# Causal attentions planned with other durations, their score maxima issued one product at a time

**Profile.** How to read it: one execution, slowest core, us unless ns; L and a number is a source line. 1 busy time by engine, 2 the same in 40 slices (tenths; PEclk the granted TensorE clock), 3 DMA queues, 4 the chain that set the end, 5 groups by cost and what they waited for, 6 DMA issues and landing times. The chain is left out here.

```text
span 1084.7 us, 16515 instructions
## 1 busy us (share of the span) xinstructions
PE 968.8 (89%) x5914; PEld 557.8 (51%) x5914; DVE 700.3 (65%) x1987; ACT 531.6 (49%) x1140; POOL 334.6 (31%) x464
## 2 busy tenths in 40 slices
PE   5999999889998888999999999999888989888795
PEld 2544454676444554433487544445546444445584
DVE  1667774587696976443323567777762688876685
ACT  3566666434788871121102557665443545555432
POOL 3311112233587871000002121112110346662432
PEclk8989999899798978999999889999989888999898
DMA  6000000100000200110000020000000000000001
GB/s 247 1 1 2 1 2 2 54 1 1 9 19 19 118 2 0 69 77 1 1 1 0 2 117 1 2 1 2 1 1 1 1 1 1 2 1 1 1 3 37
DMA packets 4325, 21.61 MB, mean 20 GB/s; under 512 B 377, under 2 KB 1657, under 8 KB 3220
## 3 DMA queue, kind: packets, MB, share of 16 engines
q1 hardware_dynamic: 4244, 20.55, 5.0%
HBM read 19.01 MB, written 1.05 MB: 18 GB/s over the span
## 5 line engine op out<-in xcount | busy, mean ns | idle before, releaser
L990 ACT ACTIVATE PB<-pair 128x1024 f32<-128x1024 f32 (+3 forms) x288 | 223.3, 812 | 138.3 <-PE pair L1746 137.1
L1250 DVE CUSTOM_DVE_ANT_0 junk<-bank,cst 128x128 bf16<-128x128 f32 (+3 forms) x384 | 171.0, 487 | 113.8 <-PE bank L1730 111.5
L822 POOL TENSOR_SCALAR_AFFINE_SELECT PB<-PB 128x256 f32<-128x256 f32 x192 | 79.1, 415 | 308.4 <-ACT PB L990 306.0
L1253 DVE TENSOR_REDUCE pmx<-bank 128x1 f32<-128x512 f32 x192 | 122.6, 685 | 48.1 <-PE bank L1730 47.4
L1730 PE MATMUL bank<-KO_r,QO_r 64*128 64x512 f32 (+3 forms) x576 | 143.2, 422 | 9.2 <-DVE A L1328 3.6
L1762 PE MATMUL pvb<-PB,V 128*32 128x512 f32 (+3 forms) x1152 | 123.7, 501 | 12.3 <-ACT PB L990 8.8
L1730 PEld LDWEIGHTS bank<-KO_r,QO_r 64*128 64x128 f32 x576 | 74.9, 193 | 107.8 <-DVE pmx L1250 40.2
L1742 PE MATMUL pair<-QO_r,KO_r 64*128 64x512 f32 (+3 forms) x576 | 116.6, 395 | 11.4 <-ACT PB L990 10.2
L828 POOL TENSOR_TENSOR parts_r<-y_f,parts_r 128x512 fp32r<-128x512 f32 x24 | 30.7, 1280 | 294.7 <-ACT parts_r L961 294.7
L1746 PE MATMUL pair<-ms,sel_r 64*128 64x512 f32 (+3 forms) x576 | 102.9, 349 | 0.0
L1061 ACT ACTIVATE KO<-pair,nm 128x128 f32<-128x128 f32 x256 | 90.2, 389 | 13.2 <-DVE nm L1473 13.0
(11 more groups left out here) (230 smaller groups left out, 1675.8 us busy)
## 6 DMA issues: line engine op xcount, KB each, us to landing
WF<-in_moe_gu SPq DMA_DIRECT2D x1, 3520.0 KB, 12.1
WA<-in_w_att SPq DMA_DIRECT2D x3, 1024.0 KB, 9.5
WF<-in_tern_w SPq DMA_DIRECT2D x1, 3072.0 KB, 11.8
V<-in_moe_d SPq DMA_DIRECT2D x1, 1792.0 KB, 7.4
xT<-in_xT SPq DMA_DIRECT2D x2, 512.0 KB, 5.9
X<-in_x SPq DMA_DIRECT2D x1, 1024.0 KB, 10.8
A<-in_rope SPq DMA_DIRECT2D x1, 1024.0 KB, 4.8
out<-X SPq DMA_DIRECT2D x2, 512.0 KB, 2.9
```

The costliest lines, as they stand in the source:

```text
L822: pool.affine_select(p2, p2, pattern=[[0, 2], [1, P]], compare_op=ALU.is_ge, fill=0.0, base=0, channel_multiplier=-1).then_inc(causal, 1)
L990: act.activation(pb[:, st % 2, 2 * i:2 * i + 2, 0:n], ps[:, :, 0:n], ACT.Exp, scale=scale)\
L1250: r_done(dve.tensor_tensor_reduce(junk[:, (r_used - 1) % 3, 0:n], ps[:, 0:n], tri[:, HALF - n:HALF], 1.0, LOWEST, ALU.add, ALU.max, accum_ ...
L1253: r_done(dve.tensor_reduce(to, ps[:, 0:n], AX.X, ALU.max))
```

**Starting point.**

| what | value |
| --- | --- |
| median of 2 runs | 1090.46 us (1087.68 to 1093.23) |
| profiled execution | 1086.44 us, span 1084.7 us |
| mean granted TensorE clock | 0.934 |
| TensorE matmul busy | 968.8 us (89%), 5914 instructions |
| VectorE busy | 700.3 us (65%), 1987 instructions |
| ScalarE busy | 531.6 us (49%), 1140 instructions |
| GpSimd busy | 334.6 us (31%), 464 instructions |

**Reference program.**

```python
x = L0_attn_x                                    # (1, 1024, 256)
x = _layernorm(x + _L0_attn_ref(x, ...))         # causal attention
x = _layernorm(x + _L0_ffn_ref(x, ...))
x = _layernorm(x + _L1_attn_ref(x, ...))         # windowed attention, planned otherwise
x = _layernorm(x + _L1_ffn_ref(x, ...))
x = _layernorm(x + _L2_attn_ref(x, ...))         # causal attention
x = _layernorm(x + _L2_ffn_ref(x, ...))
x = _layernorm(x + _L3_attn_ref(x, ...))         # causal attention, masked scores are 0
x = _layernorm(x + _L3_ffn_ref(x, ...))

def _L0_attn_ref(x, w_project, w_out):
    q, k, v = ...                                # 16 heads of 16
    att = einsum('bhqd,bhkd->bhqk', q, k) / sqrt(16)
    att = softmax(where(causal, -1e9, att))
    return einsum('bsd,od->bso', einsum('bhqk,bhkd->bhqd', att, v), w_out)
```

**Change tried.** The list of the causal attentions is made otherwise. A "max" item becomes a single product (`j` is part of the item) and is ready when one bank of the ring is free, not two; the scheduler books 0.42 ns a column + 10 ns of TensorE for one, where it booked 0.445 ns a column + 10 ns for two. The durations that it books for VectorE, ScalarE and the norms are others too. The instructions themselves and their number stay the same; their order on each engine follows the new lists.

```diff
--- before.py
+++ after.py
@@ -242,8 +242,8 @@
     clock, plan, done, bases = Clock(), [], {}, []
     first, second = halves_in(s)
     build = operands(s, first, second)
-    units = [[("max", g, t, c, i) for t in range(qh * TH, (qh + 1) * TH) for c in range(1 + qh) for i in range(TWO)]
-             + [("m", g, qh)] for g, qh in STAGES]
+    units = [[("max", g, t, c, i, j) for t in range(qh * TH, (qh + 1) * TH) for c in range(1 + qh) for i in range(TWO)
+              for j in range(TWO)] + [("m", g, qh)] for g, qh in STAGES]
     units = [u for stage in units for u in stage]
     exps = [("exp",) + step + (i,) for step in STEPS for i in range(TWO)]
     pvs = [("pv",) + step for step in STEPS]
@@ -264,20 +264,19 @@
         kind = item[0]
         start = ready(item)
         if kind == "max":
-            clock.tensor(start, columns(item) * 0.445 + 10)
-            for _ in range(TWO):
-                clock.vector(85 + 1.05 * columns(item))
+            clock.tensor(start, columns(item) * 0.42 + 10)
+            clock.vector((235 if item[2] // TH == item[3] else 150) + 1.05 * columns(item))
         elif kind == "m":
             clock.dve = max(clock.dve, start) + 650
             done[item] = clock.dve + clock.FREED
             turns.append(("mT",) + item[1:])
         elif kind == "mT":
             clock.tensor(start, clock.TURN)
-            done[item] = clock.scalar(540)
+            done[item] = clock.scalar(600)
         elif kind == "exp":
             n = columns(item)
             clock.tensor(start, 2 * n * 0.445 + 20)
-            done[item] = clock.scalar(110 + 2 * n * 0.833)
+            done[item] = clock.scalar(170 + 2 * n * 0.833)
             if item[3] >= item[2] * TH:
                 clock.pool = max(clock.pool, done[item]) + 410
                 done[item] = clock.pool + clock.FREED
@@ -287,12 +286,12 @@
             if item[3] == TH * (item[2] + 1) - 1:
                 acc = ("acc",) + item[1:3]
                 plan.append(acc)
-                clock.act = max(clock.act, clock.pe + clock.SEEN) + 540
+                clock.act = max(clock.act, clock.pe + clock.SEEN) + 600
                 done[acc] = clock.act + clock.FREED
                 accs.append(("accT",) + item[1:3])
         elif kind == "accT":
             clock.tensor(start, clock.TURN)
-            done[item] = clock.vector(620 if s != LAST_ATT else 1300)
+            done[item] = clock.vector(700 if s != LAST_ATT else 1300)
             if item[1:] == MIXED:
                 out.extend([("outT",)] + [("proj", k) for k in range(TH)] + [("new",)])
                 if SUBLAYERS[s + 1] == BIN:
@@ -300,33 +299,33 @@
         elif kind in ("outT", "new", "x1", "bin_new"):
             for _ in range(ND):
                 clock.tensor(max(start, clock.e[0]), clock.TURN)
-                done[item] = clock.scalar(560)
+                done[item] = clock.scalar(600)
         elif kind == "proj":
             clock.tensor(start, 900)
             clock.vector(850)
             if item[1] == TH - 1:
                 plan.append(("norm",))
-                clock.dve += 4200
+                clock.dve += 3700
                 done["norm"] = clock.dve + clock.FREED
         elif kind == "bin":
             clock.tensor(start, 900)
             clock.vector(1300)
             if item[1] == TH - 1:
                 plan.append(("bin_norm",))
-                clock.dve += 4200
+                clock.dve += 3700
                 done["bin_norm"] = clock.dve + clock.FREED
         elif kind == "b":
             clock.tensor(start, 1720)
-            clock.scalar(1050)
+            clock.scalar(1150)
             clock.pool = max(clock.pool, clock.act) + 1280
             done[item] = clock.pool + clock.FREED
             bases.append(item)
         elif kind == "s":
             clock.tensor(start, 2 * 230 + clock.SWITCH)
-            done[item] = clock.scalar(970)
+            done[item] = clock.scalar(1025)
         elif kind == "v":
             clock.tensor(start, 1740)
-            done[item] = clock.scalar(560)
+            done[item] = clock.scalar(600)
         elif kind == "suffix":
             clock.tensor(start, 900)
             done[item] = clock.vector(900)
@@ -342,7 +341,7 @@
         kind = item[0]
         if kind == "max":
             need = wanted(item)
-            return None if any(x not in done for x in need) else max([clock.r[1]] + [done[x] for x in need])
+            return None if any(x not in done for x in need) else max([clock.r[0]] + [done[x] for x in need])
         if kind == "m":
             n = STAGES.index(item[1:])
             return done[("mT",) + STAGES[n - 2]] if n >= 2 else 0
@@ -515,7 +514,7 @@
     return W_HALVES.index((2 if side == "k" else g // 2, half))
 
 
-R_ATT = sum({"max": 2, "accT": 1, "proj": 1}.get(item[0], 0) for item in PLANS[0]) + TH
+R_ATT = sum({"max": 1, "accT": 1, "proj": 1}.get(item[0], 0) for item in PLANS[0]) + TH
 def half_tiles(half):
     return slice(half * TH, (half + 1) * TH)
 
@@ -1274,11 +1273,10 @@
                             r_done(dve.tensor_tensor(carry[:, :], ps[:, D:2 * D], carry[:, :], ALU.add))
                         r_wait()
                     if item[0] == "max":
-                        _, g, t, c, i = item
-                        if s == 0 and item == ("max", 0, 0, 0, 0):
+                        _, g, t, c, i, j = item
+                        if s == 0 and item == ("max", 0, 0, 0, 0, 0):
                             dve.wait_ge(ld_cst, 16)
-                        for j in range(TWO):
-                            maximum(STAGES.index((g, t // TH)) % 2, t, c, TWO * i + j)
+                        maximum(STAGES.index((g, t // TH)) % 2, t, c, TWO * i + j)
                     if item[0] == "m":
                         _, g, qh = item
                         n = STAGES.index((g, qh))
@@ -1721,14 +1719,13 @@
                             last = pe.transpose(ps[:, 0, tt_ * P:(tt_ + 1) * P], nms_r[:, n % 2, tt_, :].bitcast(F32), idf)
                         last.then_inc(e_full, 1)
                     if item[0] == "max":
-                        _, g, t, c, i = item
-                        if (c, t % TH, i) == (0, 0, 0):
+                        _, g, t, c, i, j = item
+                        if (c, t % TH, i, j) == (0, 0, 0, 0):
                             pe.wait_ge(e_free, max(e_after(s, ("s", side, g, half)) for side in "qk" for half in range(t // TH + 1)))
                         n = min((t + 1) * P - c * HALF, HALF)
-                        for j in range(TWO):
-                            rows = slice(j * ROWS, (j + 1) * ROWS)
-                            pe.matmul(r_slot()[:, 0:n], qd[rows, TWO * g + i, t * P:(t + 1) * P],
-                                      kd[rows, TWO * g + i, c * HALF:c * HALF + n], start=True, stop=True).then_inc(r_full, 1)
+                        rows = slice(j * ROWS, (j + 1) * ROWS)
+                        pe.matmul(r_slot()[:, 0:n], qd[rows, TWO * g + i, t * P:(t + 1) * P],
+                                  kd[rows, TWO * g + i, c * HALF:c * HALF + n], start=True, stop=True).then_inc(r_full, 1)
                     if item[0] == "exp":
                         _, g, qh, kb, i = item
                         if kb == i == 0:
```

**Predicted.** The prediction saw no engine full in the attentions and ScalarE's wait for scores ending last in the middle stages' wide steps. It summed 1090 - 17 - 5 + 8 = 1076 us, range 1050 to 1103 us.

**After the run.** Change in run time: +1.3%.

The changed kernel took 1103.97 us (median of 11 runs, 1094.98 to 1111.89) against 1089.27 us for the kernel before, measured beside it (10 runs). The ratio is 1.0129, with a 95% interval of 1.0085 to 1.0173: slower by about 14 us (0.0129 x 1089.27). The profiled execution took 1102.59 us.

The account below looks back on a forecast made before the run.

Parts of the forecast that it names:

- wide step: Middle stages of the causal attentions: ScalarE does two exponentials in 1.94 us, idles 1.09 us; a step lasts 3.03 us.
- The saving: Causal attentions: next scores follow the value product without a pair between, 17 us in 72 steps; earlier first exponentials, 5 us.
- the 0.43 us: TensorE's idle time ahead of the value product in those steps; it was to hold one or two singles.
- the 22 us: Causal attentions: the claimed gain, 17 us behind value products and 5 us at the first exponentials.
- The charge: TensorE in the attentions: singles set apart lose side-by-side passes; 8 us charged, most falling into TensorE's gaps.
- the 50 us of the worst case: TensorE in the three attentions: added array time if no singles stay adjacent, some 16.5 us in each.
- The way to the other side: TensorE nearly full in the attentions: over half of 50 us delays the next exponential, about 1105 us; slower by over 2%: 0.18.
- The other durations: Scheduler's list for the attentions: the other changed booked durations reshuffle it, with no readable sign; no size given.

**Why the prediction was wrong.**

**The main cause of the measured outcome.** Score products that contract over 64 rows fill half of TensorE's array. The kernel before issues them in pairs, one in each half; the change lets the scheduler place each by itself, and its clock books a single with nearly what it booked for a pair. By a count over the new lists, of the 96 pairs of an attention 59 or 60 still stand side by side and 72 to 74 singles stand alone, which costs 18.9 us of array time more in the three attentions (56.3, 56.3 and 55.6 us against 49.8 us each). The traces agree: pairs that start within 20 ns of each other fell from 211 to 92. Two runs give the price of array time. The kernel before with both products of each pair in one half (49.8 us more array time) took 30 us longer, and the changed kernel with most lone products cut to 64 columns (about 31 us less) took 22 us less, 1081.44 us: 0.60 and 0.70 us per us. At these prices the 18.9 us come to 11 to 13 us, of a measured loss of about 14 us. Part of every such difference goes with the clock that an execution was granted. Among executions at 0.930 (1092.2 to 1092.6 us before, 1102.59 us after, 1116.27 us with one half, 1083.63 and 1084.03 us with the narrow products) the prices are 0.48 and 0.60, the 18.9 us come to 9 to 11 us, and the measured loss is 10 us. The singles with the old durations show the loss too (ratio 1.0156, against 1.0129 for the change).

**Where the bound was put.** The prediction said that no engine is full in the attentions (and later that TensorE is nearly full) and that ScalarE's wait for scores ends last in a wide step. The step was read rightly: it is a loop through ScalarE and TensorE. But what TensorE does inside that loop delays the next exponential, and the prediction let most of the added array time fall into TensorE's gaps, of which it had looked at one (0.43 us). The gaps are too small: over the three attentions TensorE was busy for 512 of 563 us before, and they hid only 30 to 40% of array time added or taken away (40 to 52% at the same clock).

**The saving, 17 us for the next scores straight behind the value product and 5 us for earlier first exponentials.** This is the step that failed. It was assumed that all 72 wide value products would be followed by scores. By the order of TensorE's instructions in the traces, scores follow 37 of the 72 after the change and followed 20 of them before: 17 more, at 0.23 us each an estimated 4 us. Singles still follow 29 of them, and the others went between other items, where each takes a pass. The first exponentials did not come earlier but later: at 39.4 us against 38.3 us in the first attention, and at 617.7 against 616.2 us in the second, whose first maxima start at 594.7 us in both. What did come, as the prediction had it for the 0.43 us, is shorter idle times of TensorE ahead of the value products (12.3 us before, 5.0 after) and of the score products (11.4 and 5.3). First the kernel before, then the changed one:

```profile
L1762 PE MATMUL pvb<-PB,V 128*32 128x512 f32 (+3 forms) x1152 | 123.7, 501 | 12.3 <-ACT PB L990 8.8
L1742 PE MATMUL pair<-QO_r,KO_r 64*128 64x512 f32 (+3 forms) x576 | 116.6, 395 | 11.4 <-ACT PB L990 10.2
```

```profile
L1739 PE MATMUL pair<-QO_r,KO_r 64*128 64x512 f32 (+3 forms) x576 | 142.5, 407 | 5.3 <-ACT PB L989 4.3
L1759 PE MATMUL pvb<-PB,V 128*32 128x512 f32 (+3 forms) x1152 | 127.5, 515 | 5.0 <-ACT PB L989 1.8
```

Ahead of the maxima the idle time rose from 9.2 to 18.0 us; in all TensorE idled 5 us less and was busy for 21 us more. The waits of the other engines did not fall: ScalarE's wait before its exponentials went from 138.3 to 142.6 us, VectorE's for products from 158.9 to 173.6 us. With the lone passes priced at 9 to 13 us of a loss of 10 to 14 us, nothing resolvable is left of the 22 us.

**The charge, 8 us for lost side-by-side passes.** The mechanism was right and the size nearly so: 9 to 13 us reached the end, not 8. But the two halves of the estimate were both off, for the count is 18.9 us, not the 50 us of the worst case, since 59 or 60 of 96 pairs survived in the lists, and more of each us reached the end than was thought. With this charge mended alone the forecast would still have been a faster kernel; the saving lost the direction. The way to the other side that the prediction named gave 1105 us, close to what was measured, but that is luck: it asked for over half of the 50 us on the path, and at most 13 us came; the time is where it is because the saving stayed out. The Trainium skill, "TensorE: Matmul & The Clock Gate", section "Part 3: Packing small matmuls — row/col tiling", says that small matmuls in different tiles of the array run concurrently, each starting about 4 ns behind the last; the median distance of the two products of a pair is 4 ns in the trace of the kernel before, so the trace agrees.

**The other durations, said to have no readable sign.** Mostly so in the change itself, but not by themselves: the kernel before with the new durations and its pairs kept has a ratio of 1.0112 (1.0046 to 1.0179), and with the new durations of all but the maxima 1.0008 (0.9982 to 1.0034). So booking the maxima 65 ns (unmasked) or 150 ns (masked) longer makes the pairs' lists worse. All new durations together do nothing resolvable to the singles' lists.

**What stays open.** The two parts cost 1.1% and 1.6% alone and 1.3% together (at a clock of 0.930, 5 us and about 10 us alone and 10 us together). Why they do not add up, and why the longer booking hurts the pairs' lists, was not settled; the counted array time of those lists is that of the kernel before, so their order is what is left. Two of these kernels, the changed one and the pairs with the new durations of all but the maxima, also ran at a lower mean clock than the kernel before (0.928 and 0.9275 against 0.934); why, no run tells. The change also books two singles with nearly twice the TensorE time that it booked for their pair, and no run took that apart from the early start. An attempt to give the changed lists their pairs back, with the early start kept, ended 44 us above the kernel before: TensorE idled 24 us longer ahead of the maxima, nearly all of it for VectorE to free a bank, and the second products came too late to run beside the first. It told nothing of the lone passes.

**What to carry to other kernels.**

Where two small products share the array, the pair is the unit of TensorE's time. A scheduler that may split it would have to book a lone product as a whole pass and its partner as nearly nothing, or it has no reason to keep them together (no run here tried that booking). If a unit needs two buffers, starting it with one free lets its second product block all that stands behind it in the queue, as the kernel that ended 44 us slower shows. Before counting an engine's gaps as room, price them: add a known amount of its work and read how much of it reaches the end. And a pair in the list is not yet a pair on the array; the start times in the trace tell.

**What the runs showed of the hardware.**

A lone 64-row product costs a full pass in the middle of a stream (three products in 0.45 us, where pairs put four), but nearly nothing straight behind a value product: there, by the starts in the trace of the changed kernel, the second step of the next scores (512 columns) begins 0.34 us behind the first instruction in 14 of the 18 cases with a lone product ahead of the scores (0.60 us in the other four), and 0.34 us (median of 35) without one. Of the changed kernel, the mean granted TensorE clock differs between executions and the time goes with it: 1094.98 us at 0.937, 1102.59 us at 0.930, 1106.76 us at 0.924. A difference of 1% between two kernels therefore needs many executions of both, or a comparison of executions at the same clock.
